# A graph network layer on one core: one gathered tile built by two engines instead of three, and the edge loads paired

### Which function is being tuned?

```
msg_in   = concat([x[src], x[dst], edge], axis=-1)          # 160 wide
messages = relu(msg_in @ mW1 + mb1) @ mW2 + mb2
agg      = segment_sum(messages, dst, 12500)
upd      = relu(concat([x, agg], axis=-1) @ uW1 + ub1) @ uW2 + ub2
out      = layernorm(x + upd)
```

### Which lines change?

SyncE fetches no rows any more, and there is no second column tile: from pair 11 on each pair has 7 gathered tiles and one column tile, of which ScalarE copies columns 0 to 59 and VectorE 60 to 127 (68, in 34 instructions of two). The table of column addresses holds each column's final byte address in SBUF, so that the address of an operand is the register itself instead of the register plus a base. From pair 10 on the edge features and the destinations of two pairs come by one DMA each, issued in every second step, when the later of the two pairs' slots is free. The source table is made with two neighbouring nodes in one partition, so that it is stored in runs of 1 KB instead of 512 bytes. The core of the diff:

```diff
...
 RAW = 6
 FIRST = RAW + 1
 PREP = 3
+TWOS = 10
 DFIRST = 6 * SLOTS
 SI, SR = LAST_PAIR // 3, 3
...
 EARLY = 16
 COL_FROM = 11
+COL_EVERY = 1
 COL_TILE = PT - 1
-COL_ROWS = 16
 COL_ACT = 60
 COL_LOADS = (12, 16, 12, 12, 8)
-COL_DVE = 28
+COL_DVE = 32
 COL_GROUP = 6
-ROW_GROUP = 6
-DVE_FROM = COL_ROWS + COL_ACT
+DVE_FROM = COL_ACT
 assert sum(COL_LOADS) == COL_ACT and all(n % 4 == 0 for n in COL_LOADS)
 WORD = 4
 COL_MADE = 6
-MORE_EVERY = 8
-MORE_FROM = 19
-MORE_TILE = PT - 2
-MORE_COLS = P // MORE_EVERY
+BASE = 16512 + NC * WORD
 TAB = (PAIRS + 2) // 2
-MORE = -(-(LAST_PAIR - MORE_FROM) // MORE_EVERY)
 LAST_ROWS = TILES - 1
 LAST_TILES = ((LAST_ROWS, P), (TILES, TAIL))
...
@@ -454,24 +446,15 @@
 
         def has_cols(p):
 
-            return COL_FROM <= p < PAIRS
+            return COL_FROM <= p < PAIRS and (p - COL_FROM) % COL_EVERY == 0
...
-        def has_more(p):
-
-            return MORE_FROM <= p < LAST_PAIR and (p - MORE_FROM) % MORE_EVERY == 0
-
-        def more_of(p):
-
-
-            return (p - MORE_FROM) // MORE_EVERY
-
         def gathers_of(p):
 
-            return rows_of(p) if is_last(p) else PT - has_cols(p) - has_more(p)
+            return rows_of(p) if is_last(p) else PT - has_cols(p)
...
+        def first_cols(p):
+
+            return has_cols(p) and col_before(p) is None
+
+        def zeroed_before(p):
+
+            return sum(first_cols(q) for q in range(p + 1))
...
+        def edges_here(eng, p, it, k):
+            eng.wait_ge(edge_in[k], it * 16 + 16) if p < TWOS else eng.wait_ge(edge_two_in[k // 2], two_of(p))
+
+        def dst_here(eng, p, it, k):
+            eng.wait_ge(dst_b_in[k], it * 16 + 16) if p < TWOS else eng.wait_ge(dst_two_in[k // 2], two_of(p))
...
         def column(eng, reg):
 
 
-            at = eng.snap(reg, donate=True, min_val=0, max_val=PLACE_MAX * WORD, out_of_modulus=WORD)
-            return xz[0:D, NC:XZ].bitcast(U8)[:, bass.ds(at, WORD)].bitcast(F32)
+            at = eng.snap(reg, donate=True, min_val=BASE, max_val=BASE + PLACE_MAX * WORD, out_of_modulus=WORD)
+            return xz[0:D, NC:XZ].bitcast(U8)[:, bass.ds(at - BASE, WORD)].bitcast(F32)
 
         def copy_batch(eng, copy, k, start, regs):
 
@@ -526,8 +520,9 @@
 
 
             def wide(reg, start):
-                at = eng.snap(reg, donate=True, min_val=0, max_val=PLACE_MAX * WORD, out_of_modulus=WORD)
-                return xz[0:D, start:XZ].bitcast(U8)[:, bass.ds(at, (NC + 1) * WORD)].bitcast(I32)[:, ::NC]
+                low = BASE - (NC - start) * WORD
+                at = eng.snap(reg, donate=True, min_val=low, max_val=low + PLACE_MAX * WORD, out_of_modulus=WORD)
+                return xz[0:D, start:XZ].bitcast(U8)[:, bass.ds(at - low, (NC + 1) * WORD)].bitcast(I32)[:, ::NC]
 
             return wide(first, NC), wide(second, 0)
...
         def store_rows(eng, phase, q, m):
             eng.wait_ge(rows_out[phase], q + 1)
             if m == P:
-                to = (table_src, table_dst)[phase][q * XC:(q + 1) * XC, :].rearrange("(j p) h -> p j h", j=PT)
-                of = rows[phase][:, q % SLOTS, :].rearrange("p (j h) -> p j h", j=PT)
+                to = (table_src, table_dst)[phase][q * XC:(q + 1) * XC, :].rearrange("(c p j) h -> p c (j h)", p=P, j=2)
+                of = rows[phase][:, q % SLOTS, :].rearrange("p (c w) -> p c w", w=2 * H)
...
+
+            def load_two(p, it, k):
+
+                count = count_of(p) + count_of(p + 1)
+                sp.wait_ge(pe_steps, steps_for_pre(p + 1 - SLOTS))
+                to = lhs[WIN:P, k:k + 2, :].rearrange("p s n -> p (s n)")[:, 0:count]
+                sp.dma_start(to, edgeT[:, cols(p * PW, count)]).then_inc(edge_two_in[k // 2], 16)
+                here = dst[cols(p * PW, count)].rearrange("(a n) -> a n", a=1)
+                to = dst_t[0:WIN, k:k + 2, :].rearrange("p s n -> p (s n)")[:, 0:count]
+                sp.dma_start(to, here.broadcast_to([WIN, count])).then_inc(dst_two_in[k // 2], 16)
...
                     sp.dma_start(idx_all[:, EARLY * PT:], srcT[:, EARLY * PT:PAIRS * PT]).then_inc(idx_last_in, 16)
                 if pair(it, k, -SLOTS):
                     load_window(*pair(it, k, -SLOTS))
-                if pair(it, k, -PREP):
-                    load_pair(*pair(it, k, -PREP))
-                p = it * SLOTS + k
-                if has_rows(p + PREP):
-                    load_rows(p + PREP, (k + PREP) % SLOTS)
-
-            def load_rows(p, k):
-
-                if p == COL_FROM:
-                    sp.wait_ge(cols_tabled, 6)
-                sp.wait_ge(hsum_made, p - SLOTS + 1)
-                if not has_rows(p - SLOTS):
-                    sp.wait_ge(gath_zero, p - COL_FROM + 1)
-                let(sp)
-                regs = load_regs(sp, p, 0, COL_ROWS)
-                for first in range(0, COL_ROWS, ROW_GROUP):
-                    of = [table_src[bass.ds(sp.snap(reg, donate=True, min_val=0, max_val=N - 1), 1), :] for reg in regs[first:first + ROW_GROUP]]
-                    for row in of:
-                        sp.lower_ap_dma(row)
-                    for n, row in enumerate(of):
-                        sp.dma_start(gath[first + n:first + n + 1, k, COL_TILE * H:PW], row).then_inc(rows_in[k], 16)
+                later = pair(it, k, -PREP)
+                if later and later[0] < TWOS:
+                    load_pair(*later)
+                elif later and later[0] % 2 == 0:
+                    load_two(*later)
...
                 for j in range(PT if m == P else 4):
-                    at = spot(q * XC + j * P) if m == P else spot(q * XC) + j
-                    of = slice(at, at + P) if m == P else slice(at, at - j + 4 * m, 4)
+                    at = spot(q * XC + j // 2 * NC) + j % 2 if m == P else spot(q * XC) + j
+                    of = slice(at, at - j % 2 + NC, 2) if m == P else slice(at, at - j + 4 * m, 4)
                     mm = nc.tensor.matmul(ps_pre[q % 2][0:m, j * H:(j + 1) * H], xz[0:kk, of], w[0:kk, :], start=True, stop=True)
...
-                pe.wait_ge(edge_in[k], it * 16 + 16)
+                edges_here(pe, p, it, k)
                 pe.wait_ge(rhs_made, p + 1)
...
                 for j, m in tiles_of(p):
-                    by_more = has_more(p) and j == MORE_TILE
                     by_cols = has_cols(p) and (j == col_tile(p) or j == TILES and is_last(p))
                     mm = nc.tensor.matmul(to[0:m, j * H:(j + 1) * H], lhs[:, k, j * P:j * P + m], rhs[:, k, :], start=True,
-                                          stop=not (by_cols or by_more))
-                    if by_more:
-                        pe.wait_ge(cols_more, MORE_EVERY * (more_of(p) + 1))
-                        mm = nc.tensor.matmul(to[0:m, j * H:(j + 1) * H], more_x[:, more_of(p) % 2, :], w_src[0:D, :], start=False, stop=True)
+                                          stop=not by_cols)
                     if by_cols:
-                        if p == COL_FROM:
-                            pe.wait_ge(col_zero, 1)
                         if j == col_tile(p):
                             pe.wait_ge(cols_act, col_batches(p) + is_last(p))
                             pe.wait_ge(cols_dve, 2 * col_batches(p))
@@ -954,10 +937,9 @@
 
...
             def first_regs(p):
 
                 wait_cols(act, p)
-                act_regs.append(load_regs(act, p, COL_ROWS, COL_LOADS[0]))
...
                 if has_cols(p + 2):
                     if p + 2 == COL_FROM:
                         first_regs(p + 2)
-                    held = act_regs.pop() + load_regs(act, p + 2, COL_ROWS + COL_LOADS[0], COL_LOADS[1])
-                    copy_batch(act, nc.scalar.copy, to, COL_ROWS, held)
-                    start = COL_ROWS + len(held)
+                    held = act_regs.pop() + load_regs(act, p + 2, COL_LOADS[0], COL_LOADS[1])
+                    copy_batch(act, nc.scalar.copy, to, 0, held)
+                    start = len(held)
                     for count in COL_LOADS[2:]:
                         done = copy_batch(act, nc.scalar.copy, to, start, load_regs(act, p + 2, start, count))
                         start += count
...
-                dve.wait_ge(dst_b_in[k], it * 16 + 16)
...
-                if has_rows(p):
-                    dve.wait_ge(rows_in[k], rows_got(p))
+                if first_cols(p):
+                    dve.wait_ge(gath_zero, zeroed_before(p))
                 if is_last(p):
                     dve.wait_ge(last_made, len(LAST_TILES))
-                if has_more(p):
-                    dve.wait_ge(more_zero, more_of(p) + 1)
                 at = slice(0, rows_of(p) * H)
                 nc.vector.tensor_tensor(hid[:, k, at], ps_pre[k % 2][:, at], gath[:, k, at], ALU.add).then_inc(hsum_made, 1)
-                if has_more(p + SLOTS):
-                    dve.wait_ge(hsum_made, p + 1)
-                    nc.vector.memset(gath[:, k, MORE_TILE * H:(MORE_TILE + 1) * H], 0.0).then_inc(more_zero, 1)
```

(76 more changed lines are left out.)

### What did one profiled run look like?

How to read it: one execution, slowest core, us unless ns; L and a number is a source line. 1 busy time by engine, 2 the same in 40 slices (tenths; PEclk the granted TensorE clock), 3 DMA queues, 4 the chain that set the end, 5 groups by cost and what they waited for, 6 DMA issues and landing times. The chain is left out here.

```text
span 2911.5 us, 58585 instructions
## 1 busy us (share of the span) xinstructions
PE 1846.3 (63%) x8989; PEld 1655.7 (57%) x8989; DVE 1432.2 (49%) x8189; ACT 1564.3 (54%) x12577; POOL 1360.2 (47%) x1454
## 2 busy tenths in 40 slices
PE   1554656656667667666666666656666666666677
PEld 1454555555656556556555565655555665565565
DVE  2335544554544555545455554554545544545553
ACT  1115555555656556556555555655555555555554
POOL 6325545444444444544445444444454454444441
PEclk6777666666666676666667666666666666667667
DMA  4522222222222222222222222222222222222221
GB/s 95 162 71 66 75 78 76 73 76 82 71 84 74 76 82 72 83 74 73 82 74 75 83 73 82 75 78 77 75 75 80 74 83 73 75 82 72 75 82 42
DMA packets 127267, 227.85 MB, mean 78 GB/s; under 512 B 51370, under 2 KB 76855, under 8 KB 126813
## 3 DMA queue, kind: packets, MB, share of 16 engines
q1 hardware_dynamic: 70788, 125.66, 14.8%
q0 software_dynamic: 46048, 92.83, 12.2%
q10 hardware_dynamic: 10046, 5.59, 0.8%
HBM read 214.27 MB, written 9.60 MB: 77 GB/s over the span
## 5 line engine op out<-in xcount | busy, mean ns | idle before, releaser
L806 POOL DMA_INDIRECT gath<-table_src,idx_all x1391 | 1312.1, 943 | 1484.0 <-DVE hid L1317 1054.7
L522 ACT COPY col_x<-xz 64x1 f32 x11840 | 1231.9, 187 | 679.4 <-issue 663.0
L947 PE MATMUL ps_sum<-onehot,hid 128*128 128x96 f32 x3322 | 693.1, 396 | 137.7 <-ACT rhs L1081 56.5
L947 PEld LDWEIGHTS ps_sum<-onehot,hid 128*128 128x128 f32 x3322 | 666.1, 306 | 174.3 <-issue 103.7
L1286 DVE TENSOR_SCALAR_CACHE_REDUCE lhs<-lhs,place 96x1024 f32<-96x1024 int32 x208 | 264.7, 1273 | 883.3 <-DMA lhs<-in_dst_dram 538.4
L922 PE MATMUL ps_pre<-rhs,lhs 128*128 128x128 f32 x3226 | 619.2, 368 | 74.8 <-DVE lhs L1286 46.7
L922 PEld LDWEIGHTS ps_pre<-rhs,lhs 128*128 128x128 f32 x3226 | 587.4, 280 | 93.7 <-DVE lhs L1286 55.2
L854 PE MATMUL ps_sum<-w_dst,xwin 65*96 65x128 f32 x416 | 131.5, 412 | 762.1 <-DMA xwin<-in_xT_dram 455.0
L544 DVE TENSOR_TENSOR col_x<-xz 64x2 int32 x5130 | 436.2, 150 | 216.0 <-issue 214.7
L854 PEld LDWEIGHTS ps_sum<-w_dst,xwin 65*96 65x96 f32 x416 | 70.8, 222 | 800.6 <-DMA xwin<-in_xT_dram 479.0
L1317 DVE TENSOR_TENSOR hid<-ps_pre,gath 128x1024 f32<-128x1024 f32 x202 | 246.6, 1221 | 47.9 <-issue 35.9
(11 more groups left out here) (143 smaller groups left out, 895.3 us busy)
## 6 DMA issues: line engine op xcount, KB each, us to landing
lhs<-in_dst_dram SPq DMA_DIRECT2D x207, 384.0 KB
gath<-table_src SPq DMA_DIRECT2D x3136, 0.5 KB
lhs<-in_edgeT_dram SPq DMA_DIRECT2D x207, 128.0 KB
gath<-table_src,idx_all POOLq DMA_INDIRECT x1391
table_src<-gath SPq DMA_DIRECT2D x12, 512.0 KB, 6.8
xwin<-in_xT_dram SPq DMA_DIRECT2D x208, 24.0 KB
out_dram<-late_b ACTq DMA_DIRECT2D x48, 64.0 KB, 2.4
xz<-in_xT_dram ACTq DMA_DIRECT2D x4, 512.0 KB, 5.0
```

What stands on the lines that cost most here:

```text
L522: ins = copy(col_x[:, k, start + n + j:start + n + j + 1], col)
L806: pool.indirect_dma_start(gath[0:m, k, j * H:(j + 1) * H], None, table_src, src_by_tile(p, j, m)).then_inc(gathered[k], 16)
L947: nc.tensor.matmul(bank[:, 0:WIN], hid[0:m, k, j * H:(j + 1) * H], hot(k, j, m), start=(j == 0), stop=(m == TAIL or j == PT - 1))
```

### What were the times without the change?

| | |
|---|---|
| median of 3 runs | 2917.14 us (2912.5 to 2931.79) |
| profiled execution, its own time | 2913.35 us |
| its span in the trace | 2911.5 us |
| TensorE busy | 1846.3 us, 63% |
| VectorE busy | 1432.2 us, 49% |
| ScalarE busy | 1564.3 us, 54% |
| GpSimd busy | 1360.2 us, 46% |
| mean granted TensorE clock | 0.663 |

### What was expected?

SyncE's queue was taken to bound a 13.5 us pair; without fetches ScalarE would, at 11.7 less 0.2, so 11.5 us: 2.0 us less in 197 pairs, 394 us. Forecast 2525 us, range 2400 to 2670.

### Faster or slower?

The edit saved 4.4% of the run time.

The changed kernel takes 2801.0 us (median of 10 runs, 2765.71 to 2821.03) where the kernel before takes 2920.49 us (10 runs): the ratio is 0.956, 95% interval 0.953 to 0.960. The change is faster by 4.4%, where 13.4% had been forecast, and 2801 us lies outside the range. The profiled execution took 2814.62 us, of which 2812.4 us are its span.

What follows compares the result with a forecast made beforehand.

Steps and rivals of the forecast that it cites:

- SyncE's queue: In the kernel before, 16 row fetches take 10.21 us to issue, so loads come late; this bounds the 13.5 us pair.
- it runs ahead: Without fetches SyncE needs about 2 us a pair, and its loads are issued more than a period ahead.
- next bound: After the change ScalarE bounds a pair, at 11.7 us before 0.2 us is allowed for saved register arithmetic.
- paired loads: SyncE's double loads, issued a step later, still arrive in time; landing late would make 3260 us (slower: chance 0.03).
- ScalarE's sum: Per pair: 60 copies with register reads 9.5 us, ReLU 1.15, window 0.65, node blocks about 0.4, together 11.7 us.
- off the path: GpSimd's 7 gathers a pair, 943 ns and some 0.3 us of issue each, 8.7 us, set no bound.
- final addresses: On ScalarE, saved register arithmetic gives 0.2 us a pair; more would leave TensorE as the bound near 10.5 to 11.

### Why was the prediction wrong in size and right in direction?

The prediction read the kernel before as bound by SyncE's queue, whose 16 single row fetches stood ahead of the loads of windows, edges and destinations. That was right as far as the gain goes: with the fetches alone taken out of the kernel before (and their 16 rows left out of the sum), it took 2723.03 us against 2873.99 us on the same chip, a ratio of 0.949, and the time that ScalarE waits at the node blocks fell from 267.5 us to 18.8 us between 500 and 2500 us. In the changed kernel SyncE stands before its double loads for over 2100 us in all, until TensorE has freed their slots; it runs ahead, as was said. The prediction named ScalarE as the next bound, and the chain of waits of the changed kernel runs through ScalarE and through issue time in front of its copies. It held the paired loads to be harmless: with single loads the kernel took a ratio of 0.962 where the whole change has 0.956, with intervals that overlap.

The step that failed is ScalarE's sum. GpSimd gathers the seven tiles of a pair in a burst, and from behind the third gather of a burst until about one gather after its end ScalarE starts one to three instructions every 0.7 us, where it otherwise starts a copy every 0.1 us; call this the hold. The prediction took the 60 copies of a pair at 9.5 us "with their register reads", busy and idle time of the copies' row together, as work that stays the same. The copies themselves take 5.64 us when nothing disturbs them, register reads included. The rest of that row was the hold by GpSimd's gathers, and its idle time grew from 3.35 to 4.59 us a pair: the row went from 9.6 to 11.0 us, and a pair took 13.1 us, against a forecast of 11.5. That is the main cause of the shortfall. It was shown by taking gathers away and nothing else: with one gather of seven left in each pair, the same copies had 6.0 us of idle time before them in the whole kernel instead of 904.3 us, and the kernel took 1687.65 us, 0.587 of the kernel before on the same chip, where the whole change has 0.956; with three gathers it took 1769.47 us (0.618); with all seven, but of 16 rows instead of 128, it still took 2722.97 us (0.950).

The second step that failed hangs on it: GpSimd, at 8.7 us of gathers in a pair of 11.5 us, was put "off the path". Its data came early enough: between 500 and 2500 us of the changed kernel VectorE adds a pair's gathered rows 32 us or more after the pair's last gather has ended. But its bursts set the pace of ScalarE. Why the hold grew: as long as SyncE was the bound, every burst of gathers had a pause behind it, and part of each burst fell into the time in which ScalarE waited at the node blocks anyway: of these 267.5 us, 169.5 us lie in held stretches (from 3.75 us after a burst's first gather to 1 us after its last). In the changed kernel that wait is 47.8 us, 35.2 us of it in held stretches, so ScalarE's copies run into the bursts instead; by these figures that makes up to 0.9 of the 1.24 us a pair. And 37% of the gathers stand in bursts of 13 or 14, so that the two or three gathers that cost nothing at a burst's start are lost to every second pair there. This reading of the growth rests on the two traces alone; a kernel with the bursts spaced out wasn't tried.

SyncE's slow queue was, by the same trace, in part the same thing. Between 500 and 2500 us of the kernel before, two neighbouring row fetches begin 0.40 us apart outside of the held stretches (1874 gaps) and 1.48 us apart inside (341 gaps), counting steps under 3 us. At 0.40 us each, 16 fetches would take some 6 us. So a good part of the 10.21 us that the prediction took for the cost of issuing them falls together with the gathers; no run with fetches and fewer gathers shows it by itself.

A smaller term: the prediction allowed 0.2 us a pair for final addresses. With the base added to registers again the ratio was 0.986 instead of 0.956, about 0.44 us a pair, and its trace shows the difference at VectorE's joins (436.5 us of idle time before them against 311.4 us), not at ScalarE's copies (874.9 us against 904.3 us).

What stays open: the whole change gained no more than the removal of the fetches alone. The whole change has 0.956, the removal of the fetches alone 0.949, although final addresses are worth 3%. So the other parts cost about as much: what stands between the kernel with only the fetches taken out and the one with the base added back is the 16 nodes of each pair that the first leaves undone and the second has VectorE copy, the seventh gather in place of the second column tiles, the pairing and the store (0.986/0.949, some 4%). The pairing is no more than a small part of it, by the ratio of 0.962 with single loads. 24 gathers more, at the (0.956 - 0.587) x 2873.99/1213 = 0.87 us that a gather cost when 1213 of them were taken away, make 21 us, under 1%. In the second of the two kernels 31% of the gathers stand in bursts of 13 or 14, in the first 9%; which of these parts brings that about wasn't run alone.

The Trainium skill, on the page "SBUF — State Buffer", section "SBUF: two separate sides", says that on the engines' side only the port pair that VectorE and GpSimd share causes contention and that ScalarE never waits on anyone there. ScalarE and SyncE are held here too (a beat of 0.7 us in ScalarE's copies; 1.48 us between SyncE's fetches, counted in one trace), so that pair alone can't explain what these runs show; the measurement decides. The Trainium skill, on the page "Perfetto Trace Analysis", section "Optimizing Scalar/DVE Operations", gives about 93 ns as ScalarE's overhead of one instruction on SBUF, with a profiled latency of about twice that. The trace agrees: undisturbed copies follow each other at 94 to 99 ns, and each is shown with 187 ns.

### What carries over to other kernels?

Idle time put down to "issue" in front of a row of tiny instructions is not a price of these instructions until a stretch without it has been looked at: here the same copies ran 95 ns or 0.7 us apart, and the mean of the two hid what decided it. Before forecasting what is gained by removing a bound, lay the timelines of all engines side by side for the stretches in which the next engine is slow, and see whose activity coincides. An engine that nobody waits for can still set the pace by holding others back, and taking away one limit can take away the pauses that kept this small.

### What did the runs show of the hardware that was not expected?

- From behind the third gather of a burst by GpSimd until about one gather after its end, ScalarE starts one to three instructions some 0.7 us apart or at multiples of it. In the same stretches SyncE's fetches begin 1.48 us apart instead of 0.40 us. VectorE is held less: in the kernel after the mean step between neighbouring joins is up to 0.32 us in a slot of the held stretch, against 0.07 us at a burst's start. TensorE shows no such beat: the median step from one matmul to the next is 213 ns inside and outside, though its pauses are longer inside (mean step 0.38 against 0.26 us).
- The size of the gathers hardly matters: 16 rows for 128 left 803.0 us of the 904.3 us of idle time before ScalarE's copies.
- ScalarE's register reads, 0.5 to 1.3 us each in its queue and five a pair, run ahead and leave no gap between undisturbed copies.
- TensorE's mean granted clock, a mix of its two levels, was 0.663 before (busy for 63% of the span), 0.690 after (59%) and 0.86 with one gather (81%); the 128x96 matmuls of the sums took 396 ns, 385 ns and 315 ns.
